# Attention's x1 turned in v's PSUM banks, its inverse behind the sine scans, and three gate units made at the end of gate and up

**Profile.** The page is one execution under the profiler, slowest core; times in us unless marked ns, Lnnn a source line. Parts: engine busy times, 40 slices in busy tenths (PEclk is TensorE's granted clock), DMA queues, the critical chain, the costliest instruction groups (busy, mean ns, idle before and its releaser), DMA issues. The chain is left out here.

```text
span 1773.5 us, 26457 instructions
## 1 busy us (share of the span) xinstructions
PE 1500.8 (85%) x8182; PEld 900.1 (51%) x8182; DVE 1395.9 (79%) x2115; ACT 1028.4 (58%) x1910; POOL 532.4 (30%) x338
## 2 busy tenths in 40 slices
PE   0368888888888669999999999898787783999998
PEld 0246666666666434444444444333333331888887
DVE  8658999999999847777777777689999999454454
ACT  2368998989999632222222222289999996333332
POOL 4157888878888400000000000023322321000000
PEclk9989999999999879999999999999999997999999
DMA  3012222322223223333333333368888843468986
GB/s 123 14 38 86 99 102 103 108 97 93 103 105 107 88 85 128 135 133 142 142 136 125 131 133 137 132 239 302 301 301 300 305 158 115 147 221 305 330 309 243
DMA packets 100569, 283.87 MB, mean 160 GB/s; under 512 B 18335, under 2 KB 36262, under 8 KB 100390
## 3 DMA queue, kind: packets, MB, share of 16 engines
q1 hardware_dynamic: 77478, 249.69, 38.9%
q0 software_dynamic: 6144, 16.79, 3.2%
q10 hardware_dynamic: 16896, 16.78, 2.7%
HBM read 143.90 MB, written 139.30 MB: 160 GB/s over the span
## 5 line engine op out<-in xcount | busy, mean ns | idle before, releaser
L1099 POOL TENSOR_SCALAR hd_sigq<-hd_sig 128x1024 uint16<-128x1024 f32 x96 | 100.5, 1047 | 768.1 <-ACT hd_sig L1072 547.9
L874 ACT ACTIVATE gu_up<-gu_ps 128x1024 f32<-128x1024 f32 x96 | 98.3, 1024 | 371.3 <-PE gu_ps L804 371.3
L802 PE MATMUL gu_ps<-x_parts,ffn 128*128 (+1 forms) x768 | 291.9, 380 | 4.4 <-DVE x_parts L923 4.4
L803 PE MATMUL gu_ps<-x_parts,ffn 128*128 (+1 forms) x768 | 291.8, 380 | 0.0
L804 PE MATMUL gu_ps<-x_parts,ffn 128*128 (+1 forms) x768 | 291.8, 380 | 0.0
L1238 PE MATMUL dn_ps<-ffn,dn_hi 128*128 128x256 f16 x768 | 210.4, 274 | 14.6 <-DVE dn_lo L1253 14.4
L1239 PE MATMUL dn_ps<-ffn,dn_hi 128*128 128x256 f16 x768 | 210.1, 274 | 0.0
L1240 PE MATMUL dn_ps<-ffn,dn_lo 128*128 128x256 f16 x768 | 210.1, 274 | 0.0
L802 PE MATMUL hd_ps<-x_parts,ffn 128*128 (+1 forms) x384 | 147.6, 384 | 62.3 <-ACT hd_gate L1068 58.6
L1216 ACT ACTIVATE dn_int<-x_parts,factor 128x3072 int16<-128x3072 f32 x32 | 91.3, 2855 | 179.6 <-DVE dn_res L1258 86.9
L507 POOL DMA_INDIRECT gene<-in_gene_emb,ids x128 | 151.6, 1185 | 37.0 <-issue 30.6
(11 more groups left out here) (181 smaller groups left out, 3302.0 us busy)
## 6 DMA issues: line engine op xcount, KB each, us to landing
up_scratch<-gu_up SPq DMA_DIRECT2D x96, 512.0 KB, 2.6
prod_scratch<-hd_prod SPq DMA_DIRECT2D x72, 512.0 KB, 2.9
x_parts<-prod_scratch SPq DMA_DIRECT2D x24, 1536.0 KB, 9.1
bridge<-up_scratch SPq DMA_DIRECT2D x64, 512.0 KB, 4.0
h_scratch<-h SPq DMA_DIRECT2D x32, 512.0 KB, 2.6
x2t_scratch<-x2t SPq DMA_DIRECT2D x32, 512.0 KB, 2.6
bridge<-x2t_scratch SPq DMA_DIRECT2D x32, 512.0 KB, 4.0
hd_up_last<-up_scratch SPq DMA_DIRECT2D x32, 512.0 KB, 4.1
```

Of the source, the lines that this page charges most:

```text
L802: pe.matmul(ps[:, i * CH:(i + 1) * CH], wa, hi, start=(h == 0), stop=False)
L803: pe.matmul(ps[:, i * CH:(i + 1) * CH], wa, lo, start=False, stop=False)
```

**Timings so far.**

| what | value |
|---|---|
| time, median of 3 runs | 1774.99 us (1773.97 to 1776.63) |
| the profiled execution | 1775.38 us, span 1773.5 us |
| TensorE busy in the span | 1500.8 us (85%) |
| VectorE busy | 1395.9 us (79%) |
| ScalarE busy | 1028.4 us (58%) |
| GpSimd busy | 532.4 us (30%) |
| 200 to 560 us, inside attention: TensorE, VectorE, ScalarE, GpSimd busy of 360.0 us | 318.24, 340.32, 326.11, 291.57 us |
| granted TensorE clock there | 1.00 of full speed |
| last eviction of up in `gate_up` (ScalarE, L874) starts | 1144.31 us |
| last instruction of `gate_up`'s factors (VectorE, L950) starts | 1150.83 us |
| first matmul of `hidden` (TensorE, L802) starts | 1151.52 us |

**Computes.**

```python
h = tok_embed(ids, expr)                       # layer norm with gamma, beta inside
x1 = layernorm(h)
v = x1 @ Wv.T
rotors = exp(1j * t[:, None] * freqs[None, :])
memory = cumsum(v * rotors, axis=1)            # over the 1024 tokens of a row
h = h + real(memory * conj(rotors)) @ Wo.T

x2 = act_qdq(layernorm(h))                     # one scale: the largest |x2| of all tokens
up = act_qdq(x2 @ dq(w_up).T)                  # again one scale over everything
gate = act_qdq(x2 @ dq(w_gate).T)
sig = fixed_qdq_u16(sigmoid(gate))
gate = act_qdq(gate * sig)
h = h + act_qdq(gate * up) @ dq(w_down).T
```

**Patch.** In attention the turned x1 goes into `ps_v`, half by half, instead of the two shared banks. So TensorE no longer waits there for the copies of the turned x2; it waits for the sine and cosine products of the chunk before (`spun_done`), a wait that stood ahead of the v matmuls until now. The one matmul of role g into `bank[0]` now waits for the copy of x2 from that bank. On VectorE the reciprocal of `ln_attn` is put behind the two sine scans. The PSUM tensors of the units are one set for `gate_up` and `hidden`, and the first three units of `hidden` are issued at the end of `gate_up`: unit 0 ahead of the reduction of the largest values, units 1 and 2 behind it.

```diff
@@ -528,9 +528,9 @@
                     act.activation(dst[:, i, :], src[:, i, :], ACT.Identity, bias=ln.shift[:, i:i + 1],
                                    scale=ln.inv[:, i:i + 1]).then_inc(ln.out_done, 1)
 
-            def turned(x, h, dst, ready, done):
+            def turned(x, h, dst, src, ready, done):
                 act.wait_ge(ready, KH * x.c + h + 1)
-                act.activation(dst[:, h, :], bank[h][:, :], ACT.Copy).then_inc(done, 1)
+                act.activation(dst[:, h, :], src, ACT.Copy).then_inc(done, 1)
 
             def step(g, a, s, b, c, r, d, e):
                 if d:
@@ -563,11 +563,11 @@
                     wait(act, x2_stored[d.s2], 16 * d.half)
                     wait(act, max_done, d.c - 1)
                     for h in range(KH):
-                        turned(d, h, x2t[:, d.s2, :, :], x2_turned, x2t_done)
+                        turned(d, h, x2t[:, d.s2, :, :], bank[h][:, :], x2_turned, x2t_done)
                 if b:
                     wait(act, v_done, b.c)
                     for h in range(KH):
-                        turned(b, h, x1t, x1_turned, x1t_done)
+                        turned(b, h, x1t, ps_v[:, h * CH:(h + 1) * CH], x1_turned, x1t_done)
                 if s:
                     act.wait_ge(ln_emb.inv_done, s.c + 1)
                     act.wait_ge(centred_done, TPC * (s.c + 1))
@@ -612,23 +612,21 @@
                         turn(x2, d, h, x2_turned)
                 if b:
                     pe.wait_ge(ln_attn.out_done, TPC * (b.c + 1))
+                    wait(pe, spun_done, 2 * b.c)
                     for h in range(KH):
-                        if d:
-                            pe.wait_ge(x2t_done, KH * d.c + h + 1)
                         for i in range(TPC):
-                            mm = pe.matmul(bank[h][:, i * P:(i + 1) * P], h0[:, b.s4, i, h * P:(h + 1) * P],
+                            mm = pe.matmul(ps_v[:, h * CH + i * P:h * CH + (i + 1) * P], h0[:, b.s4, i, h * P:(h + 1) * P],
                                            diag[:, i, :], start=True, stop=True)
                         mm.then_inc(x1_turned, 1)
                 if g:
                     pe.wait_ge(rows_in[g.s2], 16 * 2 * (g.half + 1))
                     wait(pe, hid_done, g.c)
-                    if b:
-                        pe.wait_ge(x1t_done, KH * b.c + 1)
+                    if d:
+                        pe.wait_ge(x2t_done, KH * d.c + 1)
                     pe.matmul(bank[0][:, :], w.vrow[:, :], rows[:, g.s2, :], start=True, stop=True)\
                       .then_inc(pre_done, 1)
                 if b:
                     pe.wait_ge(x1t_done, KH * (b.c + 1))
-                    wait(pe, spun_done, 2 * b.c)
                     for o in range(KH):
                         for h in range(KH):
                             mm = pe.matmul(ps_v[:, o * CH:(o + 1) * CH], w.wv[:, h, o * P:(o + 1) * P], x1t[:, h, :],
@@ -706,13 +704,13 @@
                 if e and not d:
                     dve.wait_ge(max_done, NC)
                     dve.tensor_reduce(w.largest[:, 0:1], chunk_max[:, :], AX_X, ALU.max).then_inc(largest_done, 1)
-                if b:
-                    inverse(ln_attn, b)
                 if c:
                     dve.wait_ge(spun_done, 2 * (c.c + 1))
                     wait(dve, im_done, c.c - 1)
                     for h in range(KH):
                         scan(c, 1, h)
+                if b:
+                    inverse(ln_attn, b)
                 if s:
                     dve.wait_ge(centred_done, TPC * (s.c + 1))
                     dve.wait_ge(ln_emb.inv_done, s.c + 1)
@@ -822,7 +820,7 @@
         up = sb("gu_up", [P, UNITS, UW])
         unit_max = sb("gu_unit_max", [P, 3, UNITS])
         chunk_max = sb("gu_chunk_max", [P, 3])
-        ps = [ctx.enter_context(nc.psum_tensor(f"gu_ps{i}", [P, UW], F32)) for i in range(UNITS)]
+        ps = w.unit_ps
         x_in = w.x_in
         up_stored = [sem(f"up_stored{u}") for u in range(UNITS)]
         int_done, hi_done, lo_done = sem("gu_int_done"), sem("gu_hi_done"), sem("gu_lo_done")
@@ -896,8 +894,12 @@
                         split_products(pe, ps[u], w.ffn[1], xhi, xlo, m.c, u).then_inc(mm_done, 1)
 
             run_steps(pe, step, OFFSETS, UNROLL, FIRST, LAST)
-            pe.wait_ge(largest_done, NC)
-            factors.reduce(pe)
+            for u in range(UNITS):
+                pe.wait_ge(up_out, UNITS * (NC - 1) + u + 1)
+                split_products(pe, ps[u], w.ffn[0], xhi, xlo, 0, u).then_inc(w.gate_mm_done, 1)
+                if u == 0:
+                    pe.wait_ge(largest_done, NC)
+                    factors.reduce(pe)
 
         @block.vector
         def _(dve):
@@ -983,11 +985,11 @@
         prod = sb("hd_prod", [P, UNITS, UW])
         unit_max = sb("hd_unit_max", [P, UNITS * NC])
         one_max = sb("hd_one_max", [P, 1])
-        ps = [ctx.enter_context(nc.psum_tensor(f"hd_ps{i}", [P, UW], F32)) for i in range(UNITS)]
+        ps = w.unit_ps
         ps_search = ctx.enter_context(nc.psum_tensor("ps_search", [P, UW], F32))
         up_in = w.up_in
         stored = [sem(f"prod_stored{u}") for u in range(UNITS)]
-        mm_done, gate_done, sig_done = sem("hd_mm_done"), sem("hd_gate_done"), sem("hd_sig_done")
+        mm_done, gate_done, sig_done = w.gate_mm_done, sem("hd_gate_done"), sem("hd_sig_done")
         sigq_done, gated_done, upq_done = sem("hd_sigq_done"), sem("hd_gated_done"), sem("hd_upq_done")
         prod_done, unit_done, largest_done = sem("hd_prod_done"), sem("hd_unit_done"), sem("hd_largest_done")
         pool_turn = sem("hd_pool_turn")
@@ -1040,8 +1042,6 @@
                         wait(pe, gate_done, UNITS * (m.c - 1) + u + 1)
                         split_products(pe, ps[u], w.ffn[0], xhi, xlo, m.c, u).then_inc(mm_done, 1)
 
-            for u in range(UNITS):
-                split_products(pe, ps[u], w.ffn[0], xhi, xlo, 0, u).then_inc(mm_done, 1)
             with search(pe):
                 run_steps(pe, attempt, *TRIES)
                 pe.wait_ge(tried_largest, UNITS * NC)
@@ -1290,10 +1290,13 @@
             w.cos, w.sin = sb(tables, "cos", [P, KH, T]), sb(tables, "sin", [P, KH, T])
             prepare(nc, io, w, dram)
             attend(nc, io, w, dram)
+        w.gate_mm_done = ctx.enter_context(nc.semaphore("gate_mm_done"))
         w.ints = sb(ctx, "x_parts", [P, 2, XHALF])
         xhi, xlo = (w.ints[:, part, :].bitcast(F16) for part in range(2))
-        gate_up(nc, w, dram, xhi, xlo)
-        hidden(nc, w, dram, xhi, xlo)
+        with ExitStack() as units:
+            w.unit_ps = [units.enter_context(nc.psum_tensor(f"unit_ps{i}", [P, UW], F32)) for i in range(UNITS)]
+            gate_up(nc, w, dram, xhi, xlo)
+            hidden(nc, w, dram, xhi, xlo)
         down(nc, w, dram, out)
```

**Outcome.** Change in run time: -1.8%.

The changed kernel takes 1743.82 us (median of 4 runs, 1740.65 to 1746.02) against 1775.81 us for the kernel before (4 runs, 1773.97 to 1778.27). The ratio is 0.982, 95% interval 0.9806 to 0.9834: 32 us faster. The profiled execution took 1743.81 us, its span is 1741.9 us.

The account below looks back on a forecast made before the run. It took VectorE to bound attention, just ahead of ScalarE and TensorE. From 1775 us it subtracted 9.5 us over about 29 attention rounds and 3 us at gate and up, giving 1762.5 us, range 1755 to 1769.

Parts of the forecast that it names:

- VectorE's wait for `ln_attn`'s root: In attention, VectorE's one regular wait, 17.8 us in 23 rounds; hiding 0.77 us a round behind the sine scans gains some 0.33.
- the ring: In attention, the loop v, sine product, scans, inverse, diag, turn, v was to take over at 15.5 us a round.
- its first term: In attention's loop, sine product to diag's start: from 401.73 to 409.27, diag hardly delayed by the later inverse.
- Diag starts at 409.27 anyway: In attention, diag is hardly delayed though ln_attn's inverse ends near 409.3 instead of 407.6.
- the inverse's end: In attention, ln_attn's inverse behind the two sine scans (2.34 us) was to end near 409.3 instead of 407.6.
- -0.77 and +0.44: In attention, a 0.77 us wait hidden each round, of which some 0.33 us is gained because v's chain takes over.
- VectorE alone needs 15.1 us: In attention, VectorE's own work was put at 15.1 us a round, below the 15.5 us of v's loop.
- The turn: In attention, x1's turn no longer waits for x2 copies, starting near 410.75 instead of 411.09; 6.44 us to v's end.
- The gate units: At the end of gate and up, hidden's first three units made early bring its first eviction forward: 3 us gained.
- The stage's barrier: At the end of gate and up, three units of 2.6 us move the barrier from about 1151.0 to 1153.1.

**Why the prediction was wrong.**

The forecast was 13 us faster (1762.5 us, range 1755 to 1769). Measured were 32 us, 1743.82 us. The direction was right, the size was not.

- **The main cause.** The prediction took VectorE's wait for `ln_attn`'s root (the standard deviation that ScalarE makes) for a gap of 0.77 us in VectorE's work. It was a link of the loop that set every attention round: scans, GpSimd's three operations (8.2 us), ScalarE's squares and root for `ln_attn` (2.4 us), reciprocal (0.2 us), scans (4.8 us), with the handovers 15.7 us in the round that was read and 15.91 us on average. Putting the reciprocal behind the first two scans took it out of the loop. That edit alone gave 14.4 us (1761.3 us, rounds of 15.44 us). With the turned x1 in v's banks as well, the next loop is shorter too, and the round is 14.98 us. The 0.93 us a round that both together save are 28 of the 32 us. That GpSimd was in the loop is shown by the kernel before with nothing reordered and GpSimd's addition of beta cut to 8 columns: its rounds took 15.72 us.
- **The two edits work together.** The bank edit alone left the round at 15.91 us and gave 3.8 us, since ScalarE's shorter wait for x1 (24.8 us before, 13.1 us with it) came back as waits at its squares. Behind the moved reciprocal it takes 0.46 us off the round. The three parts alone, 14.4, 3.8 and 3.8 us, make 22 us, and the whole 32 us.
- **The step that failed** is the length of the ring that was to hold the new round: "the loop is then v, sine product, scans, inverse, diag, turn, v: 15.5 us". (The inverse is VectorE's reciprocal for `ln_attn`, diag ScalarE's diagonal matrices made from it, the turn TensorE's product of x1 with them.) In the round that was read it closed in 15.03 us. Its largest error is its first term. From the sine product to the start of diag the prediction kept the 7.54 us of the kernel before ("Diag starts at 409.27 anyway"), and it is 7.14 us. From the start of diag to the turn it counted 1.48 us, and it is 1.32 us; the handover after v took 0.09 us more.
- **What had held the first term up** is an engine that the prediction does not name: GpSimd, adding beta. It held ScalarE, whose squares for `ln_attn` need that sum: 0.37 us in the round that was read, 6.9 us in 21 rounds, and 0.2 us in one round after the change. And it held VectorE. From the sine product to the inverse's end the prediction counted 7.6 us (401.73 to 409.3); after the change it is 6.8 us (399.89 to 406.70). Nearly all of the difference is one small operation ahead of the scans, `ln_ffn`'s shift of four columns: 0.78 us in the round that was read, 748 ns on average before and 236 ns after. The prediction took it for VectorE's own work. It was VectorE held back while GpSimd added beta: it started at 404.20 and ended at 404.98, and GpSimd's addition ended at 404.96. The scans ending earlier start GpSimd earlier, and the addition was nearly over when VectorE came to the shift (400.13 + 2.35 = 402.48 against 402.36). Of these 0.8 us diag could use only 0.4, for ScalarE reached it at 407.03, after its own work.
- **The ring was rightly named, but it does not hold the changed kernel alone.** There diag follows ScalarE's work and not the inverse. Only with ScalarE's squares cut in half did diag wait for the inverse, and the ring closed in 14.83 us.
- **VectorE's balance for one round:** the wait for the root -0.77 us, the shift of `ln_ffn` -0.51 us, the wait for v +0.51 us, and the rest -0.16 us: together -0.93 us. The rest lies where the reciprocal now runs under the end of the scans (from `ln_emb`'s reciprocal to the product behind the scans 5.30 us before, without the wait, and 5.05 us after); it is not taken apart further. The prediction had -0.77 and +0.44.
- **"VectorE alone needs 15.1 us"** fell with the shift: the changed kernel makes a round in 14.98 us and waits 0.51 us of it for v, so VectorE needs 14.5 us.
- **The turn** was right: 6.44 us from its start to v's end, before and after, and it no longer waits for the copies of x2.
- **The gate units** came out a little above the forecast: 3 us forecast, 3.7 us in the timelines, 3.8 us with that part alone. The stage's barrier was to come when the third unit ends, and it does: the first eviction stands behind TensorE (the last products start at 1123.54 us, the eviction at 1124.22 us) and not behind the factors. From the last eviction of up it is 8.81 us, where 9.5 us were forecast.
- **Most of that gain is, by an estimate, TensorE's clock.** The prediction does not name it, though its forecast, made from times of day, has it inside. Before the change TensorE stood idle in this stretch but for 0.82 us, and `hidden`'s first unit of 12 products then ran at a granted clock of 0.50, the lower of the two levels (1.2 and 2.4 GHz): 5.07 us (1151.52 to 1156.59). In the changed kernel the clock stays at 1.00 and a unit takes 2.6 us. The estimate is the difference of these two figures: about 2.5 of the 3.7 us. No run isolates it.

`hidden`'s first products in the kernel before, the first and the twelfth:

```profile
1151.52 0.59 PE L802 MATMUL hd_ps<-x_parts,ffn 128*128 128x512 f16 x1 [3.60 <-PEq L813]
...
1156.16 0.63 PE L804 MATMUL hd_ps<-x_parts,ffn 128*128 128x512 f16 x1
```

The end of gate and up in the changed kernel's timeline, to be read against the earlier trace rows, where the last of these rows waited 6.68 us:

```profile
1115.41 1.02 ACT L872 ACTIVATE gu_up<-unit_ps 128x1024 f32<-128x1024 f32 x1 [1.57 <-PE unit_ps L802]
...
1118.20 0.54 PE L132 MATMUL gu_tops<-ident,largest 128*128 128x128 f32 x3 [0.23 <-DVE largest L937]
...
1123.54 0.38 PE L802 MATMUL unit_ps<-x_parts,ffn 128*128 128x512 f16 x1
...
1124.22 1.11 ACT L1068 ACTIVATE hd_gate<-unit_ps,factor 128x1024 int16<-128x1024 f32 x1 [3.25 <-PEq L811]
```

The wait of 6.68 us for TensorE's first unit became one of 3.25 us for TensorE to reach the barrier.

What keeps the changed kernel at 14.98 us is only bounded. Cutting GpSimd's addition of beta short gave 14.95 us, cutting ScalarE's squares in half 14.90 us. So neither alone is the limit: ScalarE's row of work (14.25 us busy in a round) with its two waits for TensorE (0.3 us each) and the ring of v lie within about 0.15 us of each other. GpSimd is near too: with the squares cut in half ScalarE waits 18.5 us in 24 rounds for its sum, and the shift is held back again, to 342 ns. Why the kernel before with the short addition of beta stopped at 15.72 us is open.

**What to carry to other kernels.**

A short regular wait on the busiest engine need not be worth only its own length: follow what it waits for, and what that waited for, until the chain comes back to where it began. If every step of it starts when the one before it ends, the wait is a link of a loop, and moving it out is worth the distance to the next loop, which has to be sized with what frees up on the way. Two edits on different loops are not to be added: the second is worth nothing until the first is made. And before an operation's duration is taken as fixed, compare it with its like: here a shift of four columns took 0.78 us beside a reciprocal of four columns in 0.17 us, and it was waiting for another engine.

**What the runs showed of the hardware.**

GpSimd and VectorE hold each other back on some operations. The shift of four columns, with two tensors as inputs, took 748 ns on average in the kernel before, 236 ns in the changed kernel and 172 ns in the kernel before with GpSimd's addition cut to 8 columns. These are its groups in the kernel before and in the changed kernel, 200 to 560 us:

```profile
L651 DVE SCALAR_TENSOR_TENSOR ln_ffn_shift<-ln_ffn_total,ln_ffn_inv 128x4 f32<-128x4 f32 x22 | 16.5, 748 | 0.8
```

```profile
L649 DVE SCALAR_TENSOR_TENSOR ln_ffn_shift<-ln_ffn_total,ln_ffn_inv 128x4 f32<-128x4 f32 x24 | 5.7, 236 | 0.8
```

In the kernel before, the reciprocal right ahead of the shift, with one input, took 0.17 us in the middle of the same GpSimd operation. The other way round, GpSimd's `back_im`, which starts just behind VectorE's `back_re`, takes 3.4 us, and its two other operations of the same shape 2.35 us; the 1.05 us more are near the 1.23 us of `back_re`. That it was held back by `back_re` is argued from these figures; no run isolates it.

The Trainium skill, page "SBUF — State Buffer", section "SBUF: two separate sides", says that VectorE and GpSimd share one pair of ports as an exclusive lock, held for a whole instruction by whichever starts first, and that a VectorE operation with two inputs from SBUF needs it against a GpSimd operation that reads SBUF. The trace agrees: the shift ended 0.02 us after GpSimd's operation did (404.98 and 404.96 us), and the one-input reciprocal was not held.

TensorE's granted clock fell while it had little to do. At the end of `gate_up` in the kernel before it idled 2.82 us, worked 0.82 us and idled 3.60 us; the granted clock was 1.00 until 1147 us, 0.61 from there to 1148 us and 0.50 until about 1157.3 us, then 1.00 again. At 0.50 the products of 512 columns started 0.43 us apart, at 1.00 0.215 us apart. With the gate units in that gap the clock stayed at 1.00 from 1116 to 1136 us.
